# Spreading h of the last three chunks with transfers from SBUF to SBUF in place of selection matmuls

## The chip, the cores and the metric

The kernel runs on the 8 cores of one Trainium2 chip. Each core takes 64 of the 512 batch rows and never talks to another core. The metric is the device time of the slowest core, in microseconds (us), and lower is better.

## The reference, cut to what matters

```
h0      = relu(einsum('bid,bjd,ijs->bsd', x, x, W0) + b0)       # 512 x 128 x 32
h, direct0 = h0[:, :64], h0[:, 64:]
direct1 = relu(einsum('bid,bjd,ijs->bsd', x, h, W1) + b1)       # i: 40, j: 64, s: 128
y       = sum over d of concatenate([direct0, direct1], axis=1) # 512 x 192
```

x is 512 x 40 x 32, all in fp32. The second layer needs h, which the first layer makes: that is the only path from one layer to the other.

## The kernel before

A core's columns (64 batch rows x 32 values of d = 2048) are cut into 4 chunks of 512. For each chunk both layers form elementwise products of x with x (layer 0, 7 tiles of 120 rows) or of x with h (layer 1, 20 tiles of 128 rows), and TensorE contracts the products with the weights into one PSUM bank. The blocks (layer, chunk) run in the order (0,0), (0,1), (1,0), (0,2), (1,1), (0,3), (1,2), (1,3), which makes 108 tiles. Two neighbouring tiles of a block make an item; there are 56 items, numbered 0 to 55. An item has one of three modes, fixed by a table:

- N: TensorE multiplies in fp32, two records of a matmul for each tile.
- P: ScalarE rounds the product to fp32r (`prod_hi`, L425), GpSimd subtracts to get the rest (`prod_lo`, L356), and TensorE runs three fp32r matmuls for each tile (L594 and L596 on the high part, L602 on the low part).
- D: as P, but VectorE writes the product into PSUM and makes the low part itself (L503).

There are 28 P items and 8 D items. Each engine walks through the items in order, with all its waits in program order: an instruction that waits holds up everything behind it on its engine. The rings are `RING` = 8 items of products, `HI` = 5 of high parts and `LO` = 11 of low parts. ScalarE's high part of an item waits until TensorE has finished the item five back in the row of P and D items.

For layer 1 VectorE multiplies `x_copies` (SBUF) with h spread over 128 partitions: a bank of PSUM holds 16 rows of h, each on 8 partitions. Four such spreads (turns) serve a chunk; each is used by 5 tiles. The bank also rotates with the layer-0 operand `x_thrice`, which ScalarE copies into PSUM (`place_thrice`, L393). Turn u takes bank u modulo 4, after VectorE's last product from turn u - 4.

How h gets there now: when block (0,c) is done, ScalarE's `finish0` writes relu(h) rounded to fp32r into the upper half of `h_halves` (L374), then relu(h) in full back into PSUM (L376), then relu(direct0) (L378). VectorE's `h_low` subtracts the two and writes the lower half (L454). TensorE's `copy_h` multiplies `h_halves` with a 0/1 selection matrix into the bank (L617), four times a chunk, 16 in all. `copy_h` of chunks 1 to 3 is issued ahead of an item whose tile is 15 (`LEAD`) before the turn's first tile.

SyncE issues nearly all loads, on one queue. Its order after the start: `x_thrice` of chunk 2, `x_rot` of chunk 2 (two pieces), `x_copies` of chunk 1 (two pieces, L264), `x_thrice` of chunk 3, then after waits on VectorE's progress `x_rot` of chunk 3, `x_copies` of chunk 2 and `x_copies` of chunk 3. `x_copies` of a chunk is 1.25 MB, `x_rot` 1.64 MB, `x_thrice` 240 KB.

Items that the prediction names: 13 (the first P item, tiles 24 and 25), 17 (P, the last of block (1,0)), 30 (D, tiles 57 and 58), 31 (P, tiles 59 and 60, the last of block (1,1)), 53 (P) and 55 (P, the last).

Of the kernel before, what the change touches and what calls it, by code (L numbers as in the profile page):

```python
# [34 lines left out]
MODES = (('NNNN', 'NNNN', 'DPNP', 'PDPP'), ('NNNNNPPPNP', 'PNPPDPPNDP', 'PPNNPPPPND', 'PPPDPDPPDP'))  # L35
Item = namedtuple("Item", "block layer chunk ks tile mode")

RING, HI, LO = (8, 5, 11)
GROUP = 5

ROT_BANKS, BANKS, D_BANK = 6, 4, 4
# [3 lines left out]
PE_DELAY = {'P': 1.5, 'D': 1, 'N': 0.0}  # L45

WARM_UPS = 7
H0_AT, LEAD = (6, 15)
ACT_LAG, HLO_LAG, SUM_LAG = (9, 15, 17)
START_LAG, HLO0_LAG = (2, 6)  # L50
THRICE_LEAD = 3

ROTATED_BY = (ROT_BANKS, 7, 9, 11, 14)
# [133 lines left out]
def build(nc, x_dram, xa_dram, rot_dram, w0_ij, w0_ji, w1, pick_dram, consts_dram, y0_dram, y1_dram):  # L187
# [3 lines left out]
    with ExitStack() as ctx:  # L191
# [22 lines left out]
        x_thrice = sb("x_thrice", [128, 2, CHUNK])  # L214
        x_rot = sb("x_rot", [128, T0, CHUNK])
        x_copies = sb("x_copies", [128, 2, X_COPIES, CHUNK])
        h_halves = sb("h_halves", [128, 2, CHUNK], f32r)
        direct0 = sb("direct0", [128, CHUNKS // 2, CHUNK])
        out1 = sb("out1", [128, 2, CHUNK])
        prod = sb("prod", [128, 2 * RING, CHUNK])  # L220
# [21 lines left out]
        rot_ready = sem("rot_ready")  # L242
        thrice_ready = sem("thrice_ready")
        h_hi_ready, h_sum_ready, h_lo_ready = sem("h_hi_ready"), sem("h_sum_ready"), sem("h_lo_ready")
        h_ready = sem("h_ready")
        prod_ready, hi_ready = sem("prod_ready"), sem("hi_ready")
        pool_lo_ready, dve_lo_ready = sem("pool_lo_ready"), sem("dve_lo_ready")
        item_done = sem("item_done")
# [8 lines left out]
        @program.sync  # L257
        def _(sp):
            def load_x_copies(c, i):
                a, e = A_PIECES[i]  # L260
                first = xa_dram[c, :, a:e, :]
                src = bass.AP(first.tensor, first.offset,
                              [[0, H_ROWS], [X_COPIES * CHUNK, X_ROWS], [1, (e - a) * CHUNK]])
                sp.dma_start(x_copies[:, c % 2, a:e, :], src).then_inc(x_copies_loaded[c][i], 16)  # L264

            def load_x_thrice(c):
                src = x_dram[c, :, :].unsqueeze(1).broadcast_to([F, ROT, CHUNK])
                sp.dma_start(x_thrice[:K0, c % 2, :], src).then_inc(x_thrice_loaded[c], 16)  # L268

            def load_x_rot(c, i):  # L270
                a, e = ROT_PIECES[i]
                first = rot_dram[c, ROT * ROT * a:ROT * ROT * a + K0, :]
                src = bass.AP(first.tensor, first.offset, [[CHUNK, K0], [ROT * ROT * CHUNK, e - a], [1, CHUNK]])
                sp.dma_start(x_rot[:K0, a:e, :], src).then_inc(x_rot_loaded[c - ROTATED][i], 16)

            def load_w1(i):
                a, e = W1_PIECES[i]
                sp.dma_start(w[:, T0 + a:T0 + e, :], w1[:, a:e, :]).then_inc(w1_loaded[i], 16)

            def load_x_rows(c):  # L280
# [12 lines left out]
            load_x_thrice(1)  # L293
            sp.dma_start(consts[:], consts_dram).then_inc(consts_loaded, 16)
            load_w1(0)
            load_x_copies(0, 0)
            load_x_copies(0, 1)
            load_w1(1)
            load_w1(2)
            load_w1(3)  # L300

            for c in range(ROTATED, CHUNKS):

                sp.wait_ge(prod_ready, last_tile(block(0, c - 2)) + 1)
                load_x_thrice(c)
                if c > ROTATED:

                    sp.wait_ge(prod_ready, last_tile(block(0, c - 1)) + 1)
                for i in range(len(ROT_PIECES)):
                    load_x_rot(c, i)  # L310
                if c > ROTATED:

                    sp.wait_ge(prod_ready, last_tile(block(1, c - 3)) + 1)
                for i in range(len(A_PIECES)):
                    load_x_copies(c - 1, i)
            sp.wait_ge(prod_ready, last_tile(block(1, CHUNKS - 3)) + 1)
            for i in range(len(A_PIECES)):
                load_x_copies(CHUNKS - 1, i)

            sp.wait_ge(direct0_summed, CHUNKS // 2)  # L320
            sp.dma_start(y0_dram, y0[:]).then_inc(y_stored, 16)
            sp.wait_ge(out1_summed, CHUNKS)
            sp.dma_start(y1_dram, y1[:]).then_inc(y_stored, 16)
            sp.wait_ge(y_stored, 32)
# [36 lines left out]
        def _(act):  # L361
# [5 lines left out]
            def finish0(c):  # L367
                k = block(0, c)
                from_h, from_direct = acc[:HALF, k % 2, :], acc[HALF:, k % 2, :]
                act.wait_ge(item_done, block_done(k))  # L370
                if c >= 2:

                    act.wait_ge(h_ready, H_COPIES * (c - 1))
                nc.scalar.activation(h_halves[:HALF, c % 2, :], from_h, ACT.Relu,  # L374
                                     bias=bias_h[:HALF]).then_inc(h_hi_ready, 1)
                nc.scalar.activation(from_h, from_h, ACT.Relu, bias=bias_h[:HALF]).then_inc(h_sum_ready, 1)  # L376
                rows = slice(HALF * (c % 2), HALF * (c % 2 + 1))
                nc.scalar.activation(direct0[rows, c // 2, :], from_direct, ACT.Relu,  # L378
                                     bias=bias_direct[rows]).then_inc(direct0_ready, 1)

            def finish1(c):
                k = block(1, c)
                act.wait_ge(item_done, block_done(k))
                if c >= 2:
                    act.wait_ge(out1_summed, c - 1)
                nc.scalar.activation(out1[:, c % 2, :], acc[:, k % 2, :], ACT.Relu, bias=bias1).then_inc(out1_ready, 1)  # L386

            def place_thrice(c):
                u = BANK_TURNS.index((c, None))
# [16 lines left out]
            for g, item in enumerate(ITEMS):  # L406
# [19 lines left out]
                for k, (layer, c) in enumerate(BLOCKS):  # L426
# [4 lines left out]
                        finish1(c)  # L431
                    if layer == 0 and c >= ROTATED and n <= first_tile(k) - THRICE_LEAD < n + nt:
                        place_thrice(c)
            finish1(CHUNKS - 1)

        @program.vector
        def _(dve):
# [9 lines left out]
                                        out1[:, c % 2, :].rearrange("p (b d) -> p b d", d=D),  # L447
                                        AX, ALU.add).then_inc(out1_summed, 1)

            def h_low(c):  # L450
                k = block(0, c)
                dve.wait_ge(h_hi_ready, c + 1)
                dve.wait_ge(h_sum_ready, c + 1)
                nc.vector.tensor_tensor(h_halves[HALF:, c % 2, :], acc[:HALF, k % 2, :],  # L454
                                        h_halves[:HALF, c % 2, :].bitcast(f32), ALU.subtract).then_inc(h_lo_ready, 1)

            def multiply(n, nt):
                g, layer, c, k = TILES[n]
# [12 lines left out]
                    second = x_rot[:K0, k:k + nt, :]  # L471
                else:
                    x = k % X_COPIES
                    dve.wait_ge(h_ready, h_turns(turn_of(n)))
                    for i, (a, e) in enumerate(A_PIECES):
                        if x < e and a < x + nt and k < X_COPIES:
                            dve.wait_ge(x_copies_loaded[c][i], 16)
# [42 lines left out]
            for n, nt in GROUPS:  # L520
# [11 lines left out]
                if halved:  # L532
                    to_halve = g
                for k, (layer, c) in enumerate(BLOCKS):
                    lag = HLO0_LAG if c == 0 else HLO_LAG
                    if layer == 0 and n <= last_tile(k) + lag < n + nt:
                        h_low(c)
# [9 lines left out]
        def _(pe):  # L547
# [9 lines left out]
            def contract(g):  # L557
# [6 lines left out]
                if first and k >= 2:  # L564
# [3 lines left out]
                        pe.wait_ge(out1_ready, c + 1)  # L568
                    else:
                        pe.wait_ge(direct0_ready, c + 1)  # L570
                        pe.wait_ge(h_lo_ready, c + 1)
                for i, (a, e) in enumerate(W0_PIECES):
                    if k == 0 and a <= item.ks[0] < e:
                        pe.wait_ge(w0_summed, i + 1)
# [31 lines left out]
            def copy_h(u):  # L606
                c, b = BANK_TURNS[u]
                pe.wait_ge(h_hi_ready, c + 1)
                pe.wait_ge(h_lo_ready, c + 1)
                if u >= BANKS:  # L610

                    pe.wait_ge(prod_ready, turn_tiles(u - BANKS)[1] + 1)
                else:
                    pe.wait_ge(prod_ready, last_rotated(u) + 1)
                if u == 0:
                    pe.wait_ge(pick_h_ready, 1)
                nc.tensor.matmul(banks[:, u % BANKS, :], pick_h[:, H_ROWS * b:H_ROWS * (b + 1), :],  # L617
                                 h_halves[:, c % 2, :], start=True, stop=True).then_inc(h_ready, 1)

            pe.wait_ge(idle_ready, 1)  # L620
            for _ in range(WARM_UPS):
# [1 line left out]
            pe.wait_ge(pick_ready, 1)  # L623
            for r in range(ROT_BANKS):
                rotate(r)
            made = 0
            for n, g in enumerate(PE_ORDER):
                while made < len(BANK_TURNS):
                    c, b = BANK_TURNS[made]
                    if b is not None:  # L630
                        if n < H0_AT if c == 0 else ITEMS[g].tile < turn_tiles(made)[0] - LEAD:
                            break
                        copy_h(made)
                    made += 1
# [51 lines left out]
```

## Time and profile before

| | us |
|---|---|
| median of 3 runs (lowest, highest) | 105.67 (104.66, 105.72) |
| the profiled execution, its own time | 105.94 |
| its span, slowest core (core 2) | 103.9 |
| spans of all cores | 99.3 to 103.9 |
| TensorE, GpSimd, VectorE, ScalarE busy | 96.0, 75.1, 80.0, 52.6 |

The span runs from the first to the last instruction of the slowest core; the execution's time is 2.04 us longer. Times of rows are in us from the span's start, and line numbers are those of the listing above. Matmul records overlap, because the engine is pipelined: what a matmul costs is the distance between two starts, not its recorded length.

### The profile page before, as it was taken

What the parts mean: (1) busy time and instruction counts of PE and PEld (TensorE: products, weight loads), DVE (VectorE), ACT (ScalarE), POOL (GpSimd) and SP (SyncE); (2) the same over time, 40 slices, a digit from 0 to 9 for tenths busy, and PEclk for the clock granted to TensorE, in tenths of its full rate; (3) what the DMA queues carried; (4) which work ended last, traced back from release to release, by engine and by line L of the source; (5) the groups of instructions that cost most, each with busy time, mean ns of one, the idle gap of its engine ahead of it and who ended that gap; (6) DMA issues with size and microseconds to landing.
All of it is one profiled execution on the core that took longest, in us unless ns stands there. A gap on an engine that the chain in (4) does not pass through costs nothing.

```text
span 103.9 us, 1049 instructions; the slowest of 8 cores (99.3 to 103.9 us)
## 1 busy us (share of the span) xinstructions
PE 96.0 (92%) x323; PEld 62.7 (60%) x323; DVE 80.0 (77%) x66; ACT 52.6 (51%) x63; POOL 75.1 (72%) x40
## 2 busy tenths in 40 slices
PE   4854989999999999999999999999999999999970
PEld 3533235555444466675768858887558768888840
DVE  5308523594999999999999999998959956999102
ACT  3400020077084983629787665686960928576120
POOL 0020340002978899999999999999999999999910
PEclk9995555999999999999999999999999999999999
DMA  2779999999999650099999896000000000000000
GB/s 44 163 180 255 219 241 225 225 221 215 218 222 211 177 146 29 2 212 214 220 218 216 216 232 150 5 6 0 0 6 0 0 0 0 0 0 3 0 0 13
DMA packets 5182, 12.22 MB, mean 118 GB/s; under 512 B 817, under 2 KB 1161, under 8 KB 5177
## 3 DMA queue, kind: packets, MB, share of 16 engines
q1 hardware_dynamic: 4907, 11.91, 51.1%
q10 hardware_dynamic: 270, 0.25, 0.8%
q8 instruction: 2, 0.03, 0.2%
q14 instruction: 3, 0.02, 0.1%
HBM read 12.11 MB, written 0.05 MB: 117 GB/s over the span
## 4 chain that ended last, share of the span: by engine, by line
PE 84%; DMA 9%; SPq 2%; POOL 1%; ACT 1%; DVE 1%; issue 0%
PE acc L581 32%; PE acc L602 16%; PE acc L594 15%; PE acc L596 15%; DMA w_back<-w_ji_dram 9%; PE banks L617 4%; PE banks L554 2%; POOL w L330 1%; SPq L268 1%; ACT out L386 1%; DVE y L446 1%; SPq L285 0%; SPq L281 0%; SPq L289 0%
## 5 line engine op out<-in xcount | busy, mean ns | idle before, releaser
L356 POOL TENSOR_TENSOR prod_lo<-prod,prod_hi 128x1024 fp32r<-128x1024 f32 (+2 forms) x28 | 63.9, 2313 | 0.4 <-ACT prod_hi L425 0.4
L581 PE MATMUL acc<-prod,w 128*128 128x512 f32 (+1 forms) x76 | 38.6, 646 | 2.7 <-DVE prod L494 2.4
L494 DVE TENSOR_TENSOR prod<-banks,x_copies 128x2560 f32<-128x2560 f32 (+4 forms) x22 | 39.0, 1798 | 2.6 <-issue 1.3
L425 ACT CAST prod_hi<-prod 128x1024 fp32r<-128x1024 f32 (+2 forms) x28 | 27.7, 1018 | 15.9 <-DVE prod L494 9.0
L594 PE MATMUL acc<-prod_hi,w_hi 128*128 128x512 f32 (+1 forms) x70 | 30.7, 438 | 0.0
L596 PE MATMUL acc<-prod_hi,w_lo 128*128 128x512 f32 (+1 forms) x70 | 27.4, 391 | 0.0
L581 PEld LDWEIGHTS acc<-prod,w 128*128 128x128 f32 (+1 forms) x76 | 15.3, 206 | 18.5 <-issue 15.0
L602 PE MATMUL acc<-prod_lo,w_hi 128*128 128x512 f32 (+1 forms) x70 | 21.9, 392 | 0.0
L596 PEld LDWEIGHTS acc<-prod_hi,w_lo 128*128 128x128 f32 (+1 forms) x70 | 13.2, 188 | 4.5 <-issue 1.9
L594 PEld LDWEIGHTS acc<-prod_hi,w_hi 128*128 128x128 f32 (+1 forms) x70 | 13.2, 188 | 4.4 <-issue 1.9
L602 PEld LDWEIGHTS acc<-prod_lo,w_hi 128*128 128x128 f32 (+1 forms) x70 | 13.0, 188 | 3.2 <-POOL prod_lo L356 0.3
L494 DVE TENSOR_TENSOR prod<-banks,x_thrice 120x512 f32<-120x512 f32 (+1 forms) x10 | 8.6, 900 | 6.2 <-DMA x_thrice<-x_dram 3.3
L503 DVE TENSOR_TENSOR prod_lo<-banks,prod_hi 128x1024 fp32r<-128x1024 f32 (+1 forms) x8 | 9.7, 1216 | 1.9 <-ACT prod_hi L425 1.9
L425 ACT CAST prod_hi<-banks 128x1024 fp32r<-128x1024 f32 (+1 forms) x8 | 8.1, 1016 | 5.4 <-DVE banks L494 2.6
L330 POOL TENSOR_TENSOR w<-w,w_back 120x256 f32<-120x256 f32 (+1 forms) x2 | 2.3, 1132 | 10.8 <-DMA w_back<-w_ji_dram 10.8
L346 POOL TENSOR_TENSOR w_lo<-w,w_hi 120x896 fp32r<-120x896 f32 x1 | 2.1, 2102 | 10.4 <-ACT w_hi L415 10.4
L374 ACT ACTIVATE h_halves<-acc,consts 64x512 fp32r<-64x512 f32 x4 | 2.7, 683 | 10.9 <-PE acc L581 9.9
L554 PE MATMUL banks<-x_halves,pick 104*120 104x512 f32 x14 | 7.1, 617 | 0.4 <-DVE x_halves L512 0.4
L494 DVE TENSOR_TENSOR banks<-banks,x_copies 128x1024 f32<-128x1024 f32 x6 | 7.3, 1224 | 0.1
L341 POOL TENSOR_TENSOR w_lo<-w,w_hi 128x640 fp32r<-128x640 f32 x4 | 6.1, 1548 | 1.2 <-ACT w_hi L412 1.2
L397 ACT CAST x_halves<-x_rows 40x512 fp32r<-40x512 f32 x2 | 1.2, 618 | 10.4 <-DMA consts<-consts_dram 10.2
L446 DVE TENSOR_REDUCE y<-out 128x16 f32<-128x512 f32 x4 | 2.7, 677 | 4.9 <-ACT out L386 4.9
(26 smaller groups left out, 48.1 us busy)
## 6 DMA issues: line engine op xcount, KB each, us to landing
x_copies<-xa_dram SPq DMA_DIRECT2D x4, 768.0 KB, 16.2
x_copies<-xa_dram SPq DMA_DIRECT2D x4, 512.0 KB, 13.4
x_rot<-rot_dram SPq DMA_DIRECT2D x2, 960.0 KB, 11.4
x_rot<-rot_dram SPq DMA_DIRECT2D x2, 720.0 KB, 15.2
w<-w_dram SPq DMA_DIRECT2D x4, 320.0 KB, 15.7
x_thrice<-x_dram SPq DMA_DIRECT2D x4, 240.0 KB
w<-w_ij_dram SPq DMA_DIRECT2D x1, 300.0 KB, 6.3
w_back<-w_ji_dram SPq DMA_DIRECT2D x1, 300.0 KB, 8.9
```

The source lines that it names most:

```text
L341: nc.gpsimd.tensor_tensor(w_lo[:, T0 + a:T0 + e, :], w[:, T0 + a:T0 + e, :], w_hi[:, T0 + a:T0 + e, :].bitcast(f32), ALU.subtract).then_in ...
L356: nc.gpsimd.tensor_tensor(prod_lo[:rows, lo, :nt, :], prod[:rows, p:p + nt, :], prod_hi[:rows, hi, :nt, :].bitcast(f32), ALU.subtract).the ...
L425: nc.scalar.copy(prod_hi[:rows, hi, :nt, :], of[:rows]).then_inc(hi_ready, 1)
L446: nc.vector.tensor_reduce(y1[:, BC * c:BC * (c + 1)], out1[:, c % 2, :].rearrange("p (b d) -> p b d", d=D), AX, ALU.add).then_inc(out1_sum ...
L494: nc.vector.tensor_tensor(to, first, second, ALU.mult).then_inc(prod_ready, nt)
L503: nc.vector.tensor_tensor(prod_lo[:rows, lo, :nt, :], banks[:rows, D_BANK:D_BANK + nt, :], prod_hi[:rows, hi, :nt, :].bitcast(f32), ALU.su ...
L554: nc.tensor.matmul(banks[:K0, r % ROT_BANKS, :], pick[:, ROT * ROT * t:ROT * ROT * t + K0], x_halves[:, c, :], start=True, stop=True).then ...
L581: last = nc.tensor.matmul(to, w[:rows, t + (T0 if item.layer else 0), :], prod[:rows, slot(n) + e, :], start=first and e == 0, stop=final ...
L594: nc.tensor.matmul(to, w_hi[:rows, t, :], prod_hi[:rows, hi, e, :], start=first and e == 0, stop=False)
L596: nc.tensor.matmul(to, w_lo[:rows, t, :], prod_hi[:rows, hi, e, :], start=False, stop=False)
L602: last = nc.tensor.matmul(to, w_hi[:rows, t, :], prod_lo[:rows, lo, e, :], start=False, stop=final and e == nt - 1)
L617: nc.tensor.matmul(banks[:, u % BANKS, :], pick_h[:, H_ROWS * b:H_ROWS * (b + 1), :], h_halves[:, c % 2, :], start=True, stop=True).then_i ...
```

## The change

Chunk 0 keeps the selection matmuls and split halves. For chunks 1 to 3, `finish0` writes relu(h) in fp32 once, into `h_rows` (64 partitions in SBUF). SyncE then issues four transfers of 16 rows of `h_rows`, each row to 8 partitions of `h_copies` (256 KB each, 1 MB a chunk). ScalarE copies each of the four into its PSUM bank (`place_h`). `copy_h` on TensorE, `h_low` on VectorE and the second relu on ScalarE are gone for these chunks. `h_copies` has one buffer; `LO` goes from 11 to 9.

```diff
-RING, HI, LO = (8, 5, 11)
+RING, HI, LO = (8, 5, 9)
+H_LEAD = 10
...
+        h_rows = sb("h_rows", [HALF, 2, CHUNK])
+        h_copies = sb("h_copies", [128, H_COPIES, CHUNK])
...
+            def load_h_copies(c):
+                sp.wait_ge(h_made, c)
+                if c > 1:
+                    sp.wait_ge(h_placed, H_COPIES * (c - 1))
+                for b in range(H_COPIES):
+                    rows = h_rows[H_ROWS * b:H_ROWS * (b + 1), c % 2, :]
+                    sp.dma_start(h_copies[:, b, :], rows.unsqueeze(1).broadcast_to([H_ROWS, X_ROWS, CHUNK])
+                                 ).then_inc(h_copies_loaded[c - 1][b], 16)
...
                 for i in range(len(A_PIECES)):
                     load_x_copies(c - 1, i)
+                load_h_copies(c - 1)
             sp.wait_ge(prod_ready, last_tile(block(1, CHUNKS - 3)) + 1)
             for i in range(len(A_PIECES)):
                 load_x_copies(CHUNKS - 1, i)
+            load_h_copies(CHUNKS - 1)
...
+                else:
+                    if c > 2:
+                        for b in range(H_COPIES):
+                            act.wait_ge(h_copies_loaded[c - 3][b], 16)
+                    nc.scalar.activation(h_rows[:, c % 2, :], from_h, ACT.Relu, bias=bias_h[:HALF]).then_inc(h_made, 1)
...
+            def place_h(u):
+                c, b = BANK_TURNS[u]
+                act.wait_ge(h_copies_loaded[c - 1][b], 16)
+                act.wait_ge(prod_ready, turn_tiles(u - BANKS)[1] + 1)
+                nc.scalar.copy(banks[:, u % BANKS, :], h_copies[:, b, :]).then_inc(h_placed, 1)
...
+                for u, (c, b) in enumerate(BANK_TURNS):
+                    if c and b is not None and n <= turn_tiles(u)[0] - H_LEAD < n + nt:
+                        place_h(u)
...
-                    dve.wait_ge(h_ready, h_turns(turn_of(n)))
+                    if c:
+                        dve.wait_ge(h_placed, h_turns(turn_of(n)) - H_COPIES)
+                    else:
+                        dve.wait_ge(h_ready, h_turns(turn_of(n)))
...
-                        pe.wait_ge(h_lo_ready, c + 1)
+                        if c == 0:
+                            pe.wait_ge(h_lo_ready, 1)
```

Where `H_LEAD` puts `place_h` on ScalarE: for chunk 1 behind the high parts of items 15, 19, 22 and 24 (16 is of mode N), for chunk 2 behind items 30, 33, 36 and 37 (38 is N), for chunk 3 behind items 41, 43, 46 and 48. SyncE's order is now: `x_copies` of chunk 1, the four transfers of chunk 1, `x_thrice` and `x_rot` of chunk 3, `x_copies` of chunk 2, the four of chunk 2, `x_copies` of chunk 3, the four of chunk 3, all on the one queue.

## Rows read from the trace of the kernel before

**Rows 1.** The page's part 1: busy us, share of the span, instructions.
```profile
PE 96.0 (92%) x323; PEld 62.7 (60%) x323; DVE 80.0 (77%) x66; ACT 52.6 (51%) x63; POOL 75.1 (72%) x40
```

**Rows 2.** The page's part 2, 40 slices of 2.6 us.
```profile
PEclk9995555999999999999999999999999999999999
```

**Rows 3.** The waits from 35 to 101 us, asked for PEld, POOL and ACT.
```profile
PEld acc L602 <- POOL prod_lo L356: 0.3, 1, 0.3
...
POOL prod_lo L356 <- ACT prod_hi L425: 0.4, 1, 0.4
...
ACT prod_hi L425 <- PE acc L602: 9.5, 9, 3.0
```

**Rows 4.** GpSimd's timeline: all P items merged, then items 17, 28 with 31, 53, 55.
```profile
35.13 63.88 POOL L356 TENSOR_TENSOR prod_lo<-prod,prod_hi 128x1024 fp32r<-128x1024 f32 x28 [0.43 <-ACT prod_hi L425]
...
42.18 2.40 POOL L356 TENSOR_TENSOR prod_lo<-prod,prod_hi 128x1024 fp32r<-128x1024 f32 x1
...
57.61 4.73 POOL L356 TENSOR_TENSOR prod_lo<-prod,prod_hi 128x1024 fp32r<-128x1024 f32 x2
...
94.28 2.39 POOL L356 TENSOR_TENSOR prod_lo<-prod,prod_hi 128x1024 fp32r<-128x1024 f32 x1
...
96.63 2.38 POOL L356 TENSOR_TENSOR prod_lo<-prod,prod_hi 128x1024 fp32r<-128x1024 f32 x1
```

**Rows 5.** TensorE's timeline: low parts of items 53 and 55.
```profile
97.19 0.62 PE L602 MATMUL acc<-prod_lo,w_hi 128*128 128x512 f32 x2
...
99.91 0.61 PE L602 MATMUL acc<-prod_lo,w_hi 128*128 128x512 f32 x2
```

**Rows 6.** Groups of PE by form, 35 to 101 us; then one selection matmul's place.
```profile
L617 PE MATMUL banks<-h_halves,pick_h 128*128 128x512 f32 x12 | 4.7, 393 | 0.0
...
64.17 0.39 PE L617 MATMUL banks<-h_halves,pick_h 128*128 128x512 f32 x1
64.40 0.39 PE L594 MATMUL acc<-prod_hi,w_hi 128*128 128x512 f32 x1
```

**Rows 7.** Groups by form: the ACT and DVE steps that go.
```profile
L454 DVE TENSOR_TENSOR h_halves<-acc,h_halves 64x512 fp32r<-64x512 f32 x4 | 2.7, 684 | 0.4 <-ACT acc L376 0.3
...
L376 ACT ACTIVATE acc<-acc,consts 64x512 f32<-64x512 f32 x4 | 2.5, 634 | 0.0
```

**Rows 8.** ScalarE's timeline, 34 to 45 and 50 to 62 us.
```profile
34.01 2.94 ACT L425 CAST prod_hi<-prod 128x1024 fp32r<-128x1024 f32 x3 [1.81 <-DVE prod L494]
36.86 0.58 ACT L393 COPY banks<-x_thrice 120x512 f32<-120x512 f32 x1
37.65 1.05 ACT L425 CAST prod_hi<-prod 128x1024 fp32r<-128x1024 f32 x1 [0.21 <-DVE prod L494]
...
57.29 1.05 ACT L425 CAST prod_hi<-prod 128x1024 fp32r<-128x1024 f32 x1
```

**Rows 9.** x_copies (L264): issue times and landing, chunk 1, then chunk 2.
```profile
L264 SPq DMA_DIRECT2D x_copies<-xa_dram x2: 1017/1270/1522, 18.4 to 19.9; - x2
...
DMA to landing us min/median/max: 19.0/19.6/20.2
...
L264 SPq DMA_DIRECT2D x_copies<-xa_dram x2: 557/816/1075, 43.0 to 43.6; - x2
...
DMA to landing us min/median/max: 14.6/16.0/17.5
```

**Rows 10.** DMA view, 42 to 45 us: GB/s in 40 slices, x_rot's landings.
```profile
GB/s 0 0 0 0 0 0 0 0 0 0 0 0 0 0 0 0 0 0 0 0 0 0 0 0 0 0 0 55 55 55 27 0 82 164 246 355 328 246 300 355
...
x_rot<-rot_dram SPq DMA_DIRECT2D x1, 960.0 KB, 8.1
...
x_rot<-rot_dram SPq DMA_DIRECT2D x1, 720.0 KB, 12.9
```

**Rows 11.** Windows: us, busy by engine, PEclk, DMA share, GB/s.
```profile
7.80:18.20 10.40, 8.79 (x12) 3.82 (x13) 4.93 (x6) 0.62 (x1) 2.15 (x2) 0.51 1.01 234
...
44.20:61.10 16.90, 16.90 (x67) 11.99 (x65) 16.84 (x15) 12.53 (x15) 16.90 (x9) 1.00 0.98 219
```

More of the change, by code:

```diff
@@ L47 @@
 WARM_UPS = 7
-H0_AT, LEAD = (6, 15)
-ACT_LAG, HLO_LAG, SUM_LAG = (9, 15, 17)
+H0_AT = 6
+ACT_LAG, SUM_LAG = (9, 17)
 START_LAG, HLO0_LAG = (2, 6)
+H_LEAD = 10
 THRICE_LEAD = 3
@@ L216, in build @@
         x_copies = sb("x_copies", [128, 2, X_COPIES, CHUNK])
-        h_halves = sb("h_halves", [128, 2, CHUNK], f32r)
+        h_halves = sb("h_halves", [128, CHUNK], f32r)
+        h_rows = sb("h_rows", [HALF, 2, CHUNK])
+        h_copies = sb("h_copies", [128, H_COPIES, CHUNK])
         direct0 = sb("direct0", [128, CHUNKS // 2, CHUNK])
@@ L244, in build @@
         h_hi_ready, h_sum_ready, h_lo_ready = sem("h_hi_ready"), sem("h_sum_ready"), sem("h_lo_ready")
-        h_ready = sem("h_ready")
+        h_made, h_ready, h_placed = sem("h_made"), sem("h_ready"), sem("h_placed")
+        h_copies_loaded = [[sem(f"h_copies_loaded{c}_{b}") for b in range(H_COPIES)] for c in range(1, CHUNKS)]
         prod_ready, hi_ready = sem("prod_ready"), sem("hi_ready")
@@ L370, in finish0 @@
                 act.wait_ge(item_done, block_done(k))
[L371 to L376, printed above, removed]
+                if c == 0:
+                    nc.scalar.activation(h_halves[:HALF], from_h, ACT.Relu, bias=bias_h[:HALF]).then_inc(h_hi_ready, 1)
+                    nc.scalar.activation(from_h, from_h, ACT.Relu, bias=bias_h[:HALF]).then_inc(h_sum_ready, 1)
+                else:
[3 more added lines that the diff above has]
+                    nc.scalar.activation(h_rows[:, c % 2, :], from_h, ACT.Relu, bias=bias_h[:HALF]).then_inc(h_made, 1)
                 rows = slice(HALF * (c % 2), HALF * (c % 2 + 1))
@@ L448, in sum1, with h_low @@
                                         AX, ALU.add).then_inc(out1_summed, 1)
[L450 to L455, printed above, removed]
+            def h_low():
+                dve.wait_ge(h_hi_ready, 1)
+                dve.wait_ge(h_sum_ready, 1)
+                nc.vector.tensor_tensor(h_halves[HALF:], acc[:HALF, 0, :], h_halves[:HALF].bitcast(f32),
+                                        ALU.subtract).then_inc(h_lo_ready, 1)
             def multiply(n, nt):
@@ L534, in _ @@
                 for k, (layer, c) in enumerate(BLOCKS):
-                    lag = HLO0_LAG if c == 0 else HLO_LAG
-                    if layer == 0 and n <= last_tile(k) + lag < n + nt:
-                        h_low(c)
+                    if (layer, c) == (0, 0) and n <= last_tile(k) + HLO0_LAG < n + nt:
+                        h_low()
                     if layer == 0 and c % 2 and n <= last_tile(k) + SUM_LAG < n + nt:
@@ L570, in contract @@
                         pe.wait_ge(direct0_ready, c + 1)
-                        pe.wait_ge(h_lo_ready, c + 1)
+                        if c == 0:
+                            pe.wait_ge(h_lo_ready, 1)
                 for i, (a, e) in enumerate(W0_PIECES):
@@ L604, in contract, with copy_h @@
                 last.then_inc(item_done, 1)
[L606 to L618, printed above, removed]
+            def copy_h(b):
+                pe.wait_ge(prod_ready, last_rotated(b) + 1)
+                nc.tensor.matmul(banks[:, b, :], pick_h[:, H_ROWS * b:H_ROWS * (b + 1), :], h_halves[:],
+                                 start=True, stop=True).then_inc(h_ready, 1)
             pe.wait_ge(idle_ready, 1)
@@ L625, in _ @@
                 rotate(r)
-            made = 0
             for n, g in enumerate(PE_ORDER):
[L628 to L634, printed above, removed]
+                if n == H0_AT:
+                    pe.wait_ge(pick_h_ready, 1)
+                    pe.wait_ge(h_lo_ready, 1)
+                    for b in range(H_COPIES):
+                        copy_h(b)
                 contract(g)
```

## The prediction

> **What bounds the kernel now.** I read the page's busy shares first. TensorE is busy 96.0 us of 103.9, GpSimd 75.1 [rows 1], which invites the view that whatever leaves TensorE shortens the kernel. The timeline of GpSimd says otherwise: its 28 low parts run from 35.13 us for 63.88 us without a pause, to 99.01 [rows 4], and the waits show that GpSimd waited only 0.4 us in all, ahead of the first of them [rows 3]. So from 35 us on two engines are full side by side. TensorE waited for GpSimd 0.3 us in all there, and ScalarE waited nine times for TensorE, 9.5 us [rows 3]: ScalarE has room on average, but its high parts feed GpSimd item by item. How close the two full engines run is read at the end. GpSimd ends item 53 at 94.28 + 2.39 = 96.67, and TensorE takes it up at 97.19 [rows 4, 5]: 0.5 us of slack. For item 55 it is 99.01 against 99.91. After GpSimd's last low part about 4.9 us follow (two matmuls, the last relu, the sum, the store).
>
> **What goes.** Twelve selection matmuls leave TensorE. Each holds it 0.23 us, the distance from 64.17 to 64.40 [rows 6], so 12 x 0.23 = 2.8 us of TensorE's time. ScalarE loses three relus of 0.63 us, VectorE three subtractions of 0.68 us [rows 7]. But the low parts of GpSimd stay as many and as long, and the first one depends on items of chunk 0, which the change leaves alone. TensorE can come earlier only until it stands at GpSimd's heels: at item 53 that is after 0.5 us, and behind it nothing was removed. So the removed 2.8 us are worth 0.5 us at the end, as long as GpSimd isn't held up. The ring of low parts shrinks from 11 to 9. Nine P or D items ahead of item 55 is item 46; TensorE works at (99.91 - 97.19) / 2 = 1.36 us an item at the end [rows 5], so it finished item 46 about 9 x 1.36 = 12.2 us before its end, at 88.3, and GpSimd needs that slot at 96.63 [rows 4]: 8.3 us early. I cost the smaller ring at nothing; it would cost something only if TensorE fell 8 us further behind.
>
> **What comes: ScalarE.** Twelve copies of 128 x 512. The nearest row is the copy of `x_thrice`, 120 x 512, 0.58 us [rows 8]: 12 x 0.6 = 7.2 us, less 1.9 us for the three relus. ScalarE was busy 52.6 us [rows 1] and waits often, so 5.3 us more fit on average. What doesn't fit is a copy that waits: behind `place_h` stand the high part of the next item, then GpSimd's low part of it. So the question is when the four transfers land.
>
> **What comes: the transfers.** They are issued last on a queue that is full. What the queue does with order is seen in the landings. `x_copies` of chunk 2, second piece, was issued at 43.6 and landed 17.5 us later, at 61.1; the first at 43.0 + 14.6 = 57.6; `x_rot` ahead of them at 50.2 and 55.4 [rows 9, 10]. Issue takes a microsecond and a half for all four; landing goes in turn, at the queue's rate of 219 GB/s with 98% of the DMA engines busy [rows 11]. A transfer issued behind `x_copies` of a chunk lands behind it. How long one of 256 KB takes the trace doesn't show, since none goes from SBUF to SBUF. At 219 GB/s it is 1.2 us. From below: the best slice of the DMA view moved 355 GB/s [rows 10], 0.74 us. From above: `x_rot`'s second piece, 720 KB, landed 5.2 us after the first, 1.86 us for each 256 KB. I take 1.2, the rate that held for 17 us.
>
> The Trainium skill (SBUF — State Buffer, § Door 1: The DMA port swizzle) has a rule against this change: a transfer's bandwidth goes with the number of SBUF's 16 ports that its partitions reach, and 16 partitions reach 4 ports, measured there at 104 GB/s. Each of the four reads from 16 partitions, so by the page an estimate for one is 2.5 us. Every load of this trace reads from HBM, so no row here bears it out or refutes it.
>
> Chunk 1: `x_copies` landed at 19.9 + 20.2 = 40.15 [rows 9]. The first transfer of h can't land before 40.15 + 1.2 = 41.35. ScalarE comes to its copy at 37.44, right after the copy of `x_thrice`, and is stuck until 41.35. Then copy 0.6 and item 17's high part 1.05 [rows 8] end at 43.0 (the part ended at 38.7 before). GpSimd wants it at 42.18 [rows 4]: 0.8 us late. The next high parts come out about when GpSimd wants them.
>
> Chunk 2 is worse. All of chunk 3's loads and `x_copies` of chunk 2 are queued now behind 4 x 1.2 = 4.8 us of h and 240 KB of `x_thrice`, 1.1 us: their stream starts at 40.15 + 5.9 = 46.05, where it started at 44.0 before (first bytes 2 us into the DMA view of 42 to 45 us [rows 10]; the gap in that view is idle queue, which absorbs part of the 1 MB). So `x_copies` of chunk 2 lands 2.05 later, at 63.15, and h's first transfer, queued behind it from about 54, at 64.35. ScalarE reaches that copy after item 30's high part, near 57 to 58.5, and stands for 6 us. Then 0.6 for the copy, 1.05 for item 31's high part and 0.1 for two wake-ups: 66.1. GpSimd took item 31 up at 57.61 + 4.73 - 2.37 = 59.97 [rows 4]. It starts it 6.1 us later. The 0.8 of chunk 1 is inside this, as both are clock times.
>
> Chunk 3: nothing is queued any more, since `x_copies` of chunk 3 lands by about 76. The relu of h is made near 78, the first transfer lands 2 us + 1.2 later, near 81.5, and ScalarE, which is 6 us late too, comes there near 80. Two microseconds of standing are within its lead over GpSimd, which has items 41 and 42 to work on until 86. I cost it at nothing; without that lead it would be 1 to 2 us.
>
> From item 31 on GpSimd has the same work and runs it without a pause again, TensorE follows and ends 0.5 us closer behind it. **Sum:** 105.94 + 6.1 - 0.5 = 111.5 for an execution like the profiled one; the median of the three runs is 0.27 lower, so 111.3. With 0.74 us a transfer: the stream starts at 44.2, h lands at 62.0, item 31 at 63.75, +3.8 - 0.5, so 109.2. With 1.86: 48.7, 67.6, 69.35, +9.4 - 0.5, so 114.8.
>
> **Rivals.**
> A. The source rows are the limit. All 16 DMA engines read from 16 partitions at once, and one transfer takes double, 2.4 us. For it: each row is read eight times, a pattern that no row of the trace has. Against: four transfers in a row use different partitions, and DMA engines drift apart, as landings up to 5 us apart show. Then the stream starts at 40.15 + 9.6 + 1.1 = 50.85, h lands at 67.9 + 2.4 = 70.3, item 31 starts at 72.05: +12.1 - 0.5, so 117.5. The port rule of the Trainium skill's page named above (SBUF — State Buffer, § Door 1: The DMA port swizzle) would lead to this case.
> B. TensorE's clock. It idles some 3 us ahead of item 31's high part. In the stretch from 7.8 to 18.2 us TensorE had gaps and its granted clock was 0.51 [rows 11], the level of 1.2 GHz; four slices of the page show it [rows 2]. If that returns after the standstill, an item costs 2.7 us in place of 1.36 while GpSimd needs 2.4, and ScalarE's ring of five ties it to TensorE. Ten such microseconds cost 5 us of TensorE's work, of which its slack over GpSimd (from item 31 on 99.01 - 59.97 = 39 us of low parts against 100.5 - 64.4 = 36 us of matmuls, less 1 us of selection matmuls that go) takes 4: 1 to 3 us more, 113 to 114.
> C. The other side, not slower. If h's first transfer of chunk 2 lands while ScalarE is still on time, by 59.97 - 1.75 = 58.2, and chunk 1's by 40.5, GpSimd never stops and only the 0.5 us is left: 105.2 to 105.9. It decides at 58.2. That would take transfers that overtake the 3 MB ahead of them, for instance if the DMA engines serve reads from SBUF while those from HBM wait. For it: SBUF sources don't compete for HBM. Against: landings in order of issue, at 50.2, 55.4, 57.6, 61.1.
>
> **How the numbers follow.** The forecast's mechanism, with one transfer at 0.74 to 1.86 us: 0.62. A: 0.16. B on top of it: 0.09. C: 0.13. Its own times lie about and just below the median before, so of C I give 0.05 to faster by over 1% and 0.07 to within 1% (1% is about what a measurement of this kernel tells from no change), and the rest, with the others, to slower. The time is the forecast's, 111.3. The range reaches from 107.5, below the cheapest transfer by 1.7 us for loads that flow faster than in this execution, to 117.5, which takes A in.
>
> **What would show it.** In the profile after, ScalarE's longest idle times stand before `place_h` (about 4 us in chunk 1, 6 in chunk 2) and are released by the DMA of `h_copies`; GpSimd's chain has one pause of 5 to 6 us near 60 to 66 us and one under 1 us near 42, none behind; TensorE's last low part starts at most 0.1 us after GpSimd's end at item 53. `h_copies` of chunk 1 lands from 41 us on. It is wrong if GpSimd's low parts still run in one piece, if a transfer of h lands ahead of `x_copies` of its chunk, if the pause lies in chunk 3, or if TensorE's clock falls after 60 us.

## The result and the profile after

The change makes the kernel slower, by much less than forecast: 106.61 us (median of 4 runs, 106.45 to 108.23) against 105.38 us before, a ratio of 1.013 with a 95% interval of 1.007 to 1.018. A second set of runs gave 1.021 (1.015 to 1.028). Forecast were 111.3 us, with a range from 107.5 to 117.5, so the measured time lies below it. The chip has a second, slower state; the 108.23 us fell in it, and the ratios and their intervals compare executions of the fast state alone.

Busy shares and clock of the profile after, slowest core (line numbers are those of the changed kernel):

```profile
PE 93.5 (89%) x311; PEld 59.0 (56%) x311; DVE 78.0 (75%) x63; ACT 56.3 (54%) x72; POOL 75.5 (72%) x40
...
PEclk9997599999999999999999999999999999999999
```

TensorE lost 2.5 us of busy time against [rows 1], ScalarE gained 3.7 us. On this core the granted clock is back at its upper level from 13 us on; in [rows 2] it was back from 18 us on. GpSimd's timeline answers to [rows 4]:

```profile
33.35 7.06 POOL L372 TENSOR_TENSOR prod_lo<-prod,prod_hi 128x1024 fp32r<-128x1024 f32 x3 [0.97 <-ACT prod_hi L451]
42.14 17.98 POOL L372 TENSOR_TENSOR prod_lo<-prod,prod_hi 128x1024 fp32r<-128x1024 f32 x8 [1.72 <-ACT prod_hi L451]
61.09 39.03 POOL L372 TENSOR_TENSOR prod_lo<-prod,prod_hi 128x1024 fp32r<-128x1024 f32 x17 [0.98 <-ACT prod_hi L451]
```

The chain of 63.88 us is now in three pieces. It pauses 1.72 us ahead of its fourth low part, item 17, and 0.98 us ahead of its twelfth, item 31: the two places that the prediction named, but with the longer pause at the first of them. ScalarE's timeline shows who made it wait:

```profile
35.08 0.58 ACT L419 COPY banks<-x_thrice 120x512 f32<-120x512 f32 x1
40.49 0.59 ACT L412 COPY banks<-h_copies 128x512 f32<-128x512 f32 x1 [4.84 <-DMA h_copies<-h_rows]
41.02 1.04 ACT L451 CAST prod_hi<-prod 128x1024 fp32r<-128x1024 f32 x1
...
57.09 0.59 ACT L419 COPY banks<-x_thrice 120x512 f32<-120x512 f32 x1
59.45 0.59 ACT L412 COPY banks<-h_copies 128x512 f32<-128x512 f32 x1 [1.77 <-DMA h_copies<-h_rows]
59.97 2.00 ACT L451 CAST prod_hi<-prod 128x1024 fp32r<-128x1024 f32 x2
...
76.47 0.59 ACT L412 COPY banks<-h_copies 128x512 f32<-128x512 f32 x1 [2.47 <-DMA h_copies<-h_rows]
```

ScalarE stands at its first copy of each chunk: 4.84, 1.77 and 2.47 us, each released by the landing of h. Behind each of the first two stands a high part for which GpSimd waits. The third costs GpSimd nothing: ScalarE has lead enough there.

One measure is used from here on. On every core of the kernel before, the time from GpSimd's first low part to the end of the span is 68.72 to 68.77 us (from the eight cores' timelines and spans; for core 2, 103.9 - 35.13), while the first low part itself starts anywhere from 30.6 to 35.1 us. So this stretch tells a tenth of a microsecond where the whole time doesn't. It is called "the stretch" below. In the changed kernel it is 69.6 to 71.8 us, mean 70.80, which is 2.06 us more, with pauses of 2.30 us in the mean (item 17: 1.67, item 31: 0.51, item 22: 0.13).

The landings, in the view of x_copies (L268) and then of the four transfers of h (L287), both for chunk 2:

```profile
L268 SPq DMA_DIRECT2D x_copies<-xa_dram x2: 588/614/639, 40.6 to 41.3; - x2
...
DMA to landing us min/median/max: 14.7/16.2/17.6
...
L287 SPq DMA_DIRECT2D h_copies<-h_rows x4: 557/1216/2193, 53.2 to 56.7; - x4
...
DMA to landing us min/median/max: 5.8/6.2/6.7
```

x_copies landed at 41.3 + 17.6 = 58.9, and h, issued at 53.2, behind it, the first near 59.4. Order of issue held. But 58.9 is 25.6 us behind GpSimd's first low part, where the kernel before had 61.1 - 35.1 = 25.9: the megabyte of h ahead of it delayed it hardly at all (0.44 us in the mean of the eight cores, 24.81 after against 24.37 before).

### The profile page after: what moved, and what is told of

The parts are those of the page before. It is cut to its first block, busy times and chain, and to the rows that moved or that the text cites. A ratio compares the mean times of both kernels' runs of the same rounds, so it can differ in the third digit from the quotient of the medians.

```text
span 104.7 us, 1038 instructions; the slowest of 8 cores (100.2 to 104.7 us)
## 1 busy us (share of the span) xinstructions
PE 93.5 (89%) x311; PEld 59.0 (56%) x311; DVE 78.0 (75%) x63; ACT 56.3 (54%) x72; POOL 75.5 (72%) x40
## 4 chain that ended last, share of the span: by engine, by line
PE 40%; DMA 21%; POOL 17%; issue 11%; SPq 4%; ACT 3%; DVE 1%; POOLq 0%; ACTq 0%
POOL prod_lo L372 17%; PE acc L612 13%; DMA h_copies<-h_rows 12%; PE acc L633 9%; DMA consts<-consts_dram 9%; PE acc L625 8%; PE acc L627 8%; PE banks L584 2%; SPq L272 2%; ACT prod_hi L451 1%; PE banks L640 1%; SPq L295 1%; ACT out L405 1%; DVE x_halves L543 1%; ACT h_rows L395 1%
## 5 line engine op out<-in xcount | busy, mean ns | idle before, releaser
L612 PE MATMUL acc<-prod,w 128*128 128x512 f32 (+1 forms) x76 | 36.4, 615 | 2.2 <-DVE prod L525 1.8
L633 PE MATMUL acc<-prod_lo,w_hi 128*128 128x512 f32 (+1 forms) x70 | 22.6, 402 | 3.1 <-POOL prod_lo L372 2.8
L612 PEld LDWEIGHTS acc<-prod,w 128*128 128x128 f32 (+1 forms) x76 | 14.4, 193 | 17.3 <-issue 13.9
L412 ACT COPY banks<-h_copies 128x512 f32<-128x512 f32 x12 | 7.1, 588 | 9.1 <-DMA h_copies<-h_rows 9.1
L584 PE MATMUL banks<-x_halves,pick 104*120 104x512 f32 x14 | 6.4, 568 | 0.8 <-DVE x_halves L543 0.8
```

What stands on the lines that cost most here:

```text
L412: nc.scalar.copy(banks[:, u % BANKS, :], h_copies[:, b, :]).then_inc(h_placed, 1)
L584: nc.tensor.matmul(banks[:K0, r % ROT_BANKS, :], pick[:, ROT * ROT * t:ROT * ROT * t + K0], x_halves[:, c, :], start=True, stop=True).then ...
L612: last = nc.tensor.matmul(to, w[:rows, t + (T0 if item.layer else 0), :], prod[:rows, slot(n) + e, :], start=first and e == 0, stop=final ...
L633: last = nc.tensor.matmul(to, w_hi[:rows, t, :], prod_lo[:rows, lo, e, :], start=False, stop=final and e == nt - 1)
```

## The experiments

Each ratio is against executions of the kernel before on the same chip, taken beside those of the row; there were five such sets (the changed kernel; e1 to e4; e0, e5, e8 and e9; e6, e7 and e10; e11), so small differences between ratios of different sets tell little. The stretch and the pauses are means of the eight cores of one profiled execution. "Spans" is the mean span of all cores in all executions that the ratio uses, less the same of the kernel before. e2 and e7 leave a part of h out of the work, so that they can only be used for what they tell of time.

| | edit | ratio (95% interval) | stretch, us | pauses, us | spans, us |
|---|---|---|---|---|---|
| before | | 1 | 68.74 | 0 | |
| changed | | 1.013 (1.007 to 1.018) | 70.80 | 2.30 | |
| e0_after_again | none | 1.021 (1.015 to 1.028) | 71.08 | 2.59 | +2.5 |
| e1_h_first | h issued ahead of x_copies | 1.069 (1.066 to 1.073) | 75.59 | 7.15 | +7.1 |
| e2_pick_128 | before, selection matmuls cut | 0.997 (0.993 to 1.001) | 68.40 | 0 | -0.4 |
| e4_lo_9 | before, LO = 9 | 0.998 (0.995 to 1.002) | 68.74 | 0 | 0.0 |
| e3_lead_6 | H_LEAD 6 | 0.992 (0.990 to 0.995) | 68.54 | 0.12 | -0.3 |
| e9_lead_6_10 | 6 for chunk 1 alone | 1.017 (1.010 to 1.024) | 70.77 | 2.36 | +2.3 |
| e11_lead_10_6 | 6 for chunks 2, 3 alone | 1.005 (1.002 to 1.009) | 70.26 | 1.78 | +1.5 |
| e5_lead_6_n41 | H_LEAD 6, item 41 N | 0.986 (0.982 to 0.989) | 67.75 | 1.61 | -0.9 |
| e8_lead_6_n47 | H_LEAD 6, item 47 N | 0.982 (0.979 to 0.985) | 67.73 | 0.89 | -0.8 |
| e10_stride_4 | as e8, rows dealt by four | 0.984 (0.978 to 0.989) | 67.63 | 0.18 | -1.1 |
| e6_before_n47 | before, item 47 N | 0.994 (0.989 to 0.998) | 69.14 | 1.68 | +0.4 |
| e7_src_128 | changed, chunk 3 reads 128 partitions | one execution, 106.55 us | 70.82 | 2.31 | |

The spans bear the stretch out within 0.3 us for every kernel. The ratios hold one thing more. The time of an execution less the longest of its cores' spans is 1.8 to 3.3 us for the kernel before, mean 2.4 to 2.7 in the sets where all its spans are known, and 2.5 for e2 and e4; for the changed kernel and everything made from it, and for e6, it is 1.7 to 1.9 us, mean 1.8. So 0.6 to 0.9 us of those ratios lie outside the cores' work. e6 has no transfers of h and has this gain too, so it isn't theirs; what makes it is not shown. What a change is worth inside the kernel is read from the stretch.

**What TensorE's 2.8 us are worth (e2_pick_128, of the kernel before).**

```diff
-                nc.tensor.matmul(banks[:, u % BANKS, :], pick_h[...], h_halves[:, c % 2, :], ...)
+                cols = CHUNK if c == 0 else 128
+                nc.tensor.matmul(banks[:, u % BANKS, :cols], pick_h[...], h_halves[:, c % 2, :cols], ...)
```

> The kernel before, with the 12 selection matmuls of chunks 1 to 3 cut to 128 of their 512 columns; the rest of each bank keeps what stood in it, so part of h is left out. TensorE has some 12 x 0.17 = 2.0 us less work, all else is the same. Theory (GpSimd's 63.9 us of low parts are the second bound, half a microsecond behind TensorE): at most 0.5 us is gained, ratio 0.995 to 1.0, and GpSimd's chain keeps its 63.9 us. Rival (TensorE alone sets the time, and the changed kernel lost the gain elsewhere): 2.0 us, ratio 0.981.

Some 2 us of TensorE's work went, and the stretch fell by 0.34 us, on each core by 0.3 to 0.4. The rival, TensorE alone, had a ratio of 0.981. GpSimd's chain keeps its length:

```profile
34.38 63.88 POOL L356 TENSOR_TENSOR prod_lo<-prod,prod_hi 128x1024 fp32r<-128x1024 f32 x28 [0.44 <-ACT prod_hi L425]
```

This is the second bound: what leaves TensorE above 0.34 us is spent waiting for GpSimd. TensorE alone doesn't set the time.

**The smaller ring (e4_lo_9, of the kernel before).**

```diff
-RING, HI, LO = (8, 5, 11)
+RING, HI, LO = (8, 5, 9)
```

> The kernel before with the ring of low parts at 9 in place of 11, the one other size that the change touches. Theory: nothing waits for that ring (8 us to spare at the closest), ratio 0.997 to 1.003, GpSimd's chain without a pause. Rival: the smaller ring is where the 1% went, ratio 1.005 to 1.015 with waits of GpSimd for TensorE.

No pause, the same stretch to 0.01 us. The ring cost nothing.

**A later place for the copies (e3_lead_6).**

```diff
-H_LEAD = 10
+H_LEAD = 6
```

> The changed kernel with H_LEAD 6 in place of 10: ScalarE's copies of h stand two items later in its program, behind the high parts of items 17 and 31 or later; the transfers keep their place in the queue. Theory: the wait no longer stands ahead of a high part that GpSimd needs at once, pauses fall under 0.5 us in all, the time from GpSimd's first low part to the end to 68.3 to 69 us, ratio 0.993 to 1.002; VectorE may wait up to 1 us for a bank. Rival (the transfers disturb by their traffic or by the reads of SBUF): pauses stay, ratio 1.01.

Same transfers, same queue, and GpSimd's chain is whole again:

```profile
33.56 63.88 POOL L372 TENSOR_TENSOR prod_lo<-prod,prod_hi 128x1024 fp32r<-128x1024 f32 x28 [0.97 <-ACT prod_hi L451]
```

On seven cores the stretch is 68.37 to 68.44 us, the value of e2: the 0.34 us that the removed matmuls are worth. On one it is 69.47, with pauses at items 34 and 36. The ratio of 0.992 says more than the stretch gives, which is 0.2 us: 0.6 us of it lie outside the spans. So the traffic and ScalarE's 12 extra copies cost no more than the 0.1 us that this one core makes in the mean; the wait ahead of an urgent high part did.

**Which of the two waits costs (e9_lead_6_10, e11_lead_10_6).**

```diff
-                    if c and b is not None and n <= turn_tiles(u)[0] - H_LEAD < n + nt:
+                    if c and b is not None and n <= turn_tiles(u)[0] - (6 if c == 1 else H_LEAD) < n + nt:
```

> The changed kernel with H_LEAD 6 for chunk 1 alone; chunks 2 and 3 keep 10. It parts the loss in two. Theory: the pause at item 17 goes (mean 1.7 us in the changed kernel), but the delay it hid comes back in part at item 31, since landings are clock times of the queue: the pause there grows from a mean of 0.5 us to 1 to 2 us. Time from the first low part to the end 69 to 70.5 us, ratio 0.998 to 1.012. Rival (each pause is a cost of its own): the pause at item 31 stays at 0.5 us, 68.9 us, ratio 0.996.

Without the wait at item 17 nothing was gained: the whole loss stands at item 31, 2.33 us in the mean. That is the theory's direction, but more than the 1 to 2 us expected, and stretch and ratio lie above their ranges too. GpSimd on the core with the longest pause:

```profile
31.58 24.82 POOL L372 TENSOR_TENSOR prod_lo<-prod,prod_hi 128x1024 fp32r<-128x1024 f32 x11 [0.97 <-ACT prod_hi L451]
60.54 38.99 POOL L372 TENSOR_TENSOR prod_lo<-prod,prod_hi 128x1024 fp32r<-128x1024 f32 x17 [4.13 <-ACT prod_hi L451]
```

The rival, each pause a cost of its own, falls: it had 0.5 us at item 31. The counterpart has `(H_LEAD if c == 1 else 6)` in the same place.

> The counterpart of the run with H_LEAD 6 for chunk 1 alone: chunk 1 keeps 10, chunks 2 and 3 have 6. Theory (each pause lasts until a landing on the queue's clock, so pauses don't add up, the later one decides, and chunk 2's copy is what cost the changed kernel its 2.3 us): the pause at item 17 stays, 0.7 to 2.5 us, mean 1.6; the one at item 31 is gone; from the first low part to the end 69.5 to 70.5 us, ratio 1.002 to 1.012. Rival (the pauses are costs of their own, as long as they were): the same pause at item 17, so 0.5 us less than the changed kernel in all, 70.3 us, with nothing to tell it from the theory but the run with 6 for chunk 1 alone. If ScalarE's place matters only in chunk 2: no pause, 68.4 us, ratio 0.993.

The pause at item 17 stays at 1.64 us, the one at 31 is gone, the stretch is 70.26 us: inside the expectation. Alone the pause of chunk 1 is 1.76 us with item 22's, that of chunk 2 2.33; together they are 2.30 in the changed kernel. So they don't add up: a pause that lasts until a landing is hidden under a later one of the same queue, and the later landing decides. Keeping ScalarE on time in chunks 2 and 3 alone gained only 0.5 us, as the pause at item 17 then stands uncovered.

**The order of the queue (e1_h_first, of the changed kernel).**

```diff
+                load_h_copies(c - 1)
                 for i in range(len(A_PIECES)):
                     load_x_copies(c - 1, i)
-                load_h_copies(c - 1)
```

> The changed kernel with one move: SyncE issues the four transfers of h ahead of x_copies of the same chunk, not behind them. Theory (h lands late because it is queued behind x_copies, and ScalarE's standing stops GpSimd): the first transfer of chunk 1 lands about 5 us earlier against GpSimd's first low part, the pauses of GpSimd's chain (1.0 to 3.4 us in the changed kernel) fall under 0.3 us, and the time from GpSimd's first low part to the end falls from about 70.8 to 68.3 to 68.6 us (before: 68.75); ratio to the kernel before 0.993 to 1.0. In chunk 2 x_copies now lands later; if it lands after VectorE wants it, up to 1 us comes back there. Rival (the 12 copies load ScalarE too much wherever they stand): pauses of 1 to 3 us stay, ratio 1.01.

This expectation missed by far: 6.9% slower, with pauses of 7.1 us. The pauses at items 17 and 31 did go, but new ones stand at items 22 and 36 (1.74 and 4.68 us in the mean), the first items that need x_copies of chunk 1 and of chunk 2, and 0.69 at item 42. The waits of SyncE and VectorE's timeline, core 0:

```profile
SPq L284 <- ACT h_rows L395: 12.8, 1, 12.8
SPq L287 <- ACT h_rows L395: 10.3, 1, 10.3
```

```profile
44.45 4.55 DVE L525 TENSOR_TENSOR prod<-banks,x_copies 128x2560 f32<-128x2560 f32 x3 [3.67 <-issue]
...
69.93 5.56 DVE L525 TENSOR_TENSOR prod<-banks,x_copies 128x2560 f32<-128x2560 f32 x2 [6.24 <-issue]
```

SyncE stands 12.8 and 10.3 us waiting for h to be made, and x_copies, which needs nothing of h, is issued behind that wait, in chunk 2 after 58 us. It landed at 69.65, and VectorE, which stood 6.24 us, went on at 69.93; the row names no releaser ("issue"). I had counted the megabyte that moves ahead of x_copies and not the wait that moves with it.

**What a lone transfer costs (e7_src_128 and e10_stride_4).** In chunk 3 the queue is idle, and the first transfer of h still took 4.4 us to land in the changed kernel. Two kernels change only where it reads. e10_stride_4 is made from e8's kernel, with w1 and the selection matrix permuted to fit:

```diff
-                    rows = h_rows[H_ROWS * b:H_ROWS * (b + 1), c % 2, :]
+                    rows = h_rows[b::H_COPIES, c % 2, :]
```

e7_src_128 is made from the changed kernel; its source in chunk 3 has 128 rows, not 16 that are read eight times:

```diff
+            w_spread = w[:, T0:T0 + 4, :].rearrange("p t s -> p (t s)")
...
+                    if c == CHUNKS - 1:
+                        rows = w_spread[:, :]
```

> The changed kernel, with the four transfers of chunk 3 reading 2 KB from each of 128 partitions of the weights in place of 16 rows of h eight times: chunk 3's second layer gets no h, that part is left out. Same size, same packets, same queue, idle. If the source partitions limit the transfer, the first lands 2.2 to 2.8 us after its issue in place of 4.4, the next ones at the pace of issue, 0.6 us apart. If any read from SBUF is slow, 4.4 us stays.

> The kernel with H_LEAD 6 and item 47 in mode N, and the rows of h dealt out to the four turns with a step of four (turn b holds rows b, b + 4, ...; W1's tiles and the selection matrix are permuted to fit). Each transfer still reads 16 rows, each eight times, but they are spread over partitions 0 to 63 in place of 16 neighbours. Theory (the ports that the source partitions reach limit a transfer that runs alone): the first transfer of chunk 3, which finds an idle queue, lands 3.0 to 3.4 us after its issue, not 4.4, and the four of a chunk come closer. Rival (the number of source rows, or a fixed cost of SBUF reads, limits): 4.3 to 4.4 us as before. Time: 0 to 0.5 us less than with neighbouring rows, ratio 0.977 to 0.984, as GpSimd's pause at item 46 (mean 0.8 us) shrinks.

Issue to landing of chunk 3's four transfers, first of the changed kernel, then of e10_stride_4, then of e7_src_128 (the least is the first transfer's):

```profile
L287 SPq DMA_DIRECT2D h_copies<-h_rows x4: 557/1258/1932, 72.1 to 75.3; - x4
...
DMA to landing us min/median/max: 4.4/5.8/6.0
```

```profile
L287 SPq DMA_DIRECT2D h_copies<-h_rows x4: 553/648/1311, 71.4 to 73.4; - x4
...
DMA to landing us min/median/max: 3.2/4.3/5.2
```

```profile
L292 SPq DMA_DIRECT2D h_copies<-w x4: 545/594/602, 72.4 to 74.3; - x4
...
DMA to landing us min/median/max: 2.4/2.5/2.6
```

4.4 us from 16 neighbouring partitions, 3.2 from 16 spread over 64, 2.4 from 128 (means of the eight cores: 4.36, 3.15 and 2.41). The first step isn't one of the number of rows, and the last rules out that every read from SBUF is slow. If the transfer proper halves from the first to the second, it takes 2.4 and then 1.2 us on top of a fixed 1.9, an estimate, and 0.6 more gives 2.5 for 128 partitions, against 2.4 measured. The Trainium skill (SBUF — State Buffer, § Door 1: The DMA port swizzle) has 4, 8 and 16 ports for these three sources and 104 GB/s for 4. The three times agree with it: 256 KB in 2.4 us are 108 GB/s. In e7 the number of source rows changed along with the partitions, so the step from 3.2 to 2.4 is not shown to be the ports' alone.

The time hardly moved: GpSimd's pause, which stands at item 52 and not at 46 as I had written, fell from 0.80 to 0.18 us, the stretch by 0.1. TensorE set the end there: it takes up the last low part 1.9 us after GpSimd has made it in e10 and 1.3 in e8, against 0.6 in e3.

**Does the freed time pay once GpSimd is relieved? (e5, e8, e6)** A P item turned into N takes a low part of 2.4 us from GpSimd and gives TensorE 0.35 us more to do (an N item holds it 1.72 us, a P item 1.36).

```diff
-'PPNNPPPPND', 'PPPDPDPPDP'
+'PPNNPNPPND', 'PPPDPDPPDP'    # item 41, e5_lead_6_n41
+'PPNNPPPPND', 'PNPDPDPPDP'    # item 47, e8_lead_6_n47 and e6_before_n47
```

> The changed kernel with H_LEAD 6 and item 41 in mode N in place of P: one low part of 2.4 us leaves GpSimd, its high part leaves ScalarE, TensorE gets 0.35 us more. Theory (TensorE has 2.3 us of unused time since the selection matmuls went, because GpSimd sets the end): the time falls by 1.5 to 2.1 us against H_LEAD 6 alone, ratio to the kernel before 0.972 to 0.98, TensorE without waits at the end. Rival (VectorE and ScalarE are as close behind): under 1 us, with pauses of GpSimd for ScalarE in chunk 3; ratio 0.983 to 0.992.

> As the run with item 41 in mode N, but with item 47, in the last block, in its place: the transfers of h keep the lead over GpSimd that they have in the kernel with H_LEAD 6 until item 46. Theory: the same 1.5 to 2.1 us, ratio 0.972 to 0.98. If the landings of h of chunk 2 and 3 bind once GpSimd runs earlier, this one is faster than the one with item 41; if the order of the last block (VectorE, ScalarE) binds, it is slower, up to 0.992.

> The kernel before with item 47 in mode N in place of P, nothing else. Theory: with the selection matmuls in place TensorE is full, so relieving GpSimd of 2.4 us gives nothing and TensorE's 0.35 us more is lost: ratio 1.0 to 1.006. Rival (GpSimd alone sets the end, and the same step would have gained without any change to h): ratio 0.98 to 0.985, as with the transfers.

e8 is the fastest kernel of the study, 1.8% below before; 1.0 us of that is the stretch's, 0.75 lie outside the spans. Against H_LEAD 6 alone both gained less than the 1.5 to 2.1 us expected: 0.8 us of the stretch. e5 came out as its rival had it (a gain under 1 us, GpSimd waiting for ScalarE in chunk 3, a ratio of 0.986): a pause of 1.57 us returns at its 21st low part, item 46, the first that needs h of chunk 3. In e8 the pause is 0.80 us, at item 52, and TensorE is behind GpSimd at the end. The same step without the transfers (e6) made the stretch 0.40 us longer, as expected: TensorE was full. Its ratio, 0.994, lies below the 1.0 to 1.006 expected. Its spans are 0.4 us longer, as the stretch says, and the time outside them is 0.9 us shorter than that of the kernel before.

**Once more (e0_after_again).**

> The changed kernel once more, for a second profile and a ratio on the chip of the runs beside it. Theory: GpSimd's chain pauses 1 to 3.5 us in all on a core, at its 4th and 12th low part (items 17 and 31); from its first low part to the end 69.6 to 71.8 us; ratio 1.007 to 1.018. If the pauses vary by core, the core whose x_copies land latest against its first low part has the longest.

The stretch is 71.08 us in the mean, 69.7 to 73.5 by core, with pauses of 1.2 to 5.0 us: wider than expected, and the ratio lies above its range. On core 0 there is no pause at item 17 at all, as h of chunk 1 landed there 5.0 us behind the first low part, where the other cores had 6.0 to 8.5. On core 1, x_copies of chunk 1 landed latest against the first low part, 7.7 us behind it, and its pauses are the longest.

## Why the prediction was wrong

The direction, the mechanism and the two places were right: GpSimd as the second bound (e2), the smaller ring at nothing (e4), ScalarE stuck at `place_h` behind x_copies in the queue (the landings, e3), no cost in chunk 3. The failing step is the term of item 31 in chunk 2, "It starts it 6.1 us later." It measured 2.3 us, the mean of the pauses. From its parts:

- "their stream starts at 40.15 + 5.9 = 46.05, where it started at 44.0 before", a delay of 2.05 us for x_copies of chunk 2. Measured against the first low part it was 0.44 us (24.37 before, 24.81 after). The queue stood nearly idle before from 39 to 44 us, and h's megabyte went into that hole. I had named the hole and credited it with too little: 3.4 us for the four transfers on core 2 (39.9 to 43.3) in place of 4.8, and 1.1 us for x_thrice, part of which was through already. The windows of before and after:

```profile
39.00:42.00 3.00, 3.00 (x12) 1.75 (x10) 3.00 (x3) 1.02 (x1) 3.00 (x2) 1.00 0.06 20
```

```profile
39.90:43.30 3.40, 3.19 (x12) 1.80 (x10) 0.17 (x1) 2.78 (x4) 1.68 (x2) 1.00 0.82 224
43.30:58.90 15.60, 14.38 (x57) 10.46 (x57) 15.60 (x13) 11.93 (x16) 15.49 (x8) 1.00 0.99 217
```

  The stream behind it took 15.6 us in place of the 17 assumed. That x_copies of chunk 3, issued 1.6 us later now, no longer shares the queue's last microseconds would do that; it is argued, not shown.
- "At 219 GB/s it is 1.2 us": h's first transfer landed 0.67 us behind x_copies (mean, chunk 2). At that rate 0.67 us carry little more than half of its 256 KB, so the rest had moved before x_copies landed.
- The working took its clock times from core 2, the slowest, whose x_copies of chunk 2 landed 25.9 us behind its first low part where the mean was 24.4. That is 1.5 us.

Together 1.6 + 0.5 + 1.5 = 3.6 us of the 3.8 missing. The gain of "0.5 us" at the end measured 0.34.

The term of chunk 1 was too small: "0.8 us late", and the pause at item 17 is 1.67 us in the mean, the longer of the two. The working had the first transfer of h land 6.2 us behind the first low part (41.35 - 35.13); it landed 7.07 us behind it. By the prediction's own signs it should have been one pause of 5 to 6 us at item 31 and one under 1 us at item 17. That the loss isn't the sum of the pauses was right ("both are clock times"), and e9 and e11 show it.

The miss of the whole time is larger than that of the mechanism. In the profiled executions, core 2 both times, the sum gave 111.5 us and 106.46 were measured. Of these 5.1 us the stretch has 3.0 (71.3 in place of 74.4), the part ahead of the first low part 1.8 (33.35 in place of 35.13), and 0.3 lie outside the span. With the last two as they were before, the same stretch would have given 108.5 us, inside the range. The clock of this core was at its lower level for 10.3 us ahead of the first low part before and for 3.5 us after, which fits the 1.8 us; no experiment takes it alone. The ends of the range have a slip too: 109.2, 114.8 and 117.5 leave out the 0.27 us that 111.3 takes off.

Of the rivals, A (the source rows are the limit) has its mechanism right where a transfer is alone (e7, e10) and doesn't decide here: the transfers that count stood in a full queue, where the last of the four landed 3.3 us behind x_copies in chunk 1 and 4.4 us in chunk 2, not 9.6. B, TensorE's clock, did occur, though not on core 2 and not at item 31: on cores 3 and 4 the granted clock fell for 3.4 us behind the pause at item 17. TensorE was busy for 2.35 of the 4.1 us before it fell (core 3):

```profile
38.00:42.10 4.10, 2.35 (x10) 1.28 (x8) 1.06 (x1) 3.67 (x5) 2.06 (x1) 1.00 0.98 224
42.10:45.50 3.40, 3.02 (x7) 2.47 (x8) 3.40 (x3) 1.36 (x3) 3.40 (x3) 0.50 1.05 221
```

It cost next to nothing: the stretch less the pauses is 68.5 us on all eight cores, with and without it. In e0 it fell on core 1 for 6.8 us, and a pause of 0.78 us at item 27, found on no other core, follows it. In e1 it fell on all eight cores behind the long pause at item 36, for 3.4 to 6.9 us. C (h lands in time) failed at its own threshold: h of chunk 2 landed 25.5 us behind the first low part in the mean, where 58.2 - 35.13 = 23.1 was needed.

What stays open: what makes the time outside the spans shorter by 0.6 to 0.9 us in all kernels but e2 and e4, and why the first low part starts anywhere within 3 to 4 us from core to core; some of the late ones had the low clock before it, some didn't. Whether h issued on another engine's queue would land earlier wasn't tried.

## What to carry to other kernels

Where two engines are full side by side, work taken from one is worth only its distance to the other (0.34 us here); take work from both (e8), and the stretch falls by 1.0 us. When a step gets a wait for a transfer, place it in its engine's program behind the work that others wait for, not as early as possible: four tiles less of lead took 2.3 us off the stretch (70.80 to 68.54). When transfers are put ahead of others on a queue, the wait of the issuing engine moves with them (e1), and an idle hole in the queue takes in bytes for little (a megabyte for 0.44 us here). And when a ratio gains more than the engines' work explains, look at a kernel that lacks the change (e6) before the change gets the credit.

## What was not expected of the hardware

The last of four transfers of 256 KB, from 16 partitions each, landed 3.3 us behind the load ahead of them on a full queue (chunk 1, mean), but on an idle queue the first alone took 4.4 us to land, and all four 9.0 us (72.1 to 81.1). The same bytes to the same place took 2.4 us when read from 128 partitions. The source counts for the issue too: on the idle queue SyncE held each of the third and fourth for 1.9 to 2.1 us from neighbouring rows, and for 0.6 us from 128 partitions. And on two cores of eight TensorE's clock came down to its lower level for 3.4 us in the middle of the kernel, behind two waits of about 1 us each; on the six others it did not.
